# Four graph layers on one core: statistics of the second norm on ScalarE, a bank for source picks, weights' products moved

## The edit

ScalarE takes the statistics of tiles 2 and 3 of the second norm: its relu sums each row on the way, a second pass squares the difference from the mean and sums that, and four small steps write mean and variance; VectorE keeps tiles 0 and 1. The first round's source and destination picks go to bank 2 instead of bank 5, so z's turns, which write bank 5, no longer wait until VectorE has read the picks; that wait moves behind the turns. The four filling matmuls ahead of the turns go, and five others are added earlier in the program. The weights' products stand right behind the turns, ahead of the first step of the query product instead of behind it.

```diff
--- before.py
+++ after.py
@@ -243,7 +243,7 @@
             "out_done", "vector_order", "scalar_order", "pool_order", "consts", "tables",
             "eps_column", "ln_var", "ln_std", "ln_coef", "h_ready", "z_ready",
             "bias_top", "bias_turned", "bias_column", "bias_spread", "bias_low", "lows_mm", "lows_ready", "weights_exp", "turned", "t_ready",
-            "x_sums", "z_scalar", "w_hi", "pick_zeros", "meets_ready", "ranks_mm", "outer_ready", "outer_mm", "counts_ready", "ends_mm", "w_whole", "w_mixed", "t_vector", "ends_ready", "rounds_ready", "slots_ready", "slots_mm",
+            "x_sums", "z_scalar", "h_sums", "w_hi", "pick_zeros", "meets_ready", "ranks_mm", "outer_ready", "outer_mm", "counts_ready", "ends_mm", "w_whole", "w_mixed", "t_vector", "ends_ready", "rounds_ready", "slots_ready", "slots_mm",
             "picks_ready", "rows_ready", "picks_mm", "weights_mm", "weights_read", "round_steps", "built", "pair_mm", "pair_steps",
             "evacuated", "staged", "b_out0", "b_out1", "b_out2", "c2_in", "qkv_mm",
             "qkv_ready",
@@ -276,6 +276,10 @@
             return qkv_group[(6, 7)[n] if n < 2 else (n + 1) * NT - 1]
 
         assert qkv_end(LAST_V[0] - 1) + RING < NG - 1 and len(qkv_group) == (3 * NT - 1) * NT
+        def edges_of(r):
+
+            return bank[2 if type(r) is int else 5][:, 0:4 * SLOTS].rearrange("p (q b s) -> p q b s", q=2, b=2)
+
         chunk_w = bank[4][:, 0:2 * H * GROUP]
 
         def from_tables(b):
@@ -472,9 +476,22 @@
             act.wait_ge(S["scalar_order"], 1)
             ln_stds(0)
             act.wait_ge(S["ln_coef"], NT)
-            for t in range(NT):
+            for t in range(2):
                 nc.scalar.activation(h_sb[:, t, :], x_sb[:, t, :], ACT.Relu, bias=shift[:, t:t + 1],
                                      scale=rstd[:, t:t + 1]).then_inc(S["h_ready"], 1)
+            for t in (2, 3):
+                nc.scalar.activation(h_sb[:, t, :], x_sb[:, t, :], ACT.Relu, bias=shift[:, t:t + 1],
+                                     scale=rstd[:, t:t + 1], accum_out=x_sums[:, t - 2:t - 1]
+                                     ).then_inc(S["h_ready"], 1)
+            act.wait_ge(S["h_ready"], NT)
+            nc.scalar.activation(x_means[:, :], x_sums[:, :], ACT.Copy, scale=-1.0 / D).then_inc(S["h_sums"], 1)
+            act.wait_ge(S["h_sums"], 1)
+            for t in (2, 3):
+                nc.scalar.activation(z_sb[:, t, :], h_sb[:, t, :], ACT.Square, bias=x_means[:, t - 2:t - 1],
+                                     accum_out=x_squares[:, t - 2:t - 1]).then_inc(S["h_sums"], 1)
+            nc.scalar.activation(mv[:, 2:4, 0], x_means[:, :], ACT.Copy, scale=-1.0).then_inc(S["ln_var"], 1)
+            act.wait_ge(S["h_sums"], 3)
+            nc.scalar.activation(mv[:, 2:4, 1], x_squares[:, :], ACT.Copy, scale=1.0 / D).then_inc(S["ln_var"], 1)
             ln_stds(1)
             act.wait_ge(S["ln_coef"], 2 * NT)
             for t in (2, 3):
@@ -802,7 +819,7 @@
             def slot_columns(r, base, c):
 
                 dve.wait_ge(S["picks_mm"], r + 1)
-                of = bank[5][:, 0:4 * SLOTS].rearrange("p (q b s) -> p q b s", q=2, b=2)
+                of = edges_of(r)
                 step(base + 1, nc.vector.tensor_copy(picked[:, :, c], of[:, :, 0, c]))
                 held_wait(base)
                 step(base + 2, nc.vector.copy_predicated(picked[:, :, c], with_second(c, 2), of[:, :, 1, c]))
@@ -882,12 +899,9 @@
             settle()
             dve.wait_ge(S["pick_zeros"], 1)
             slot_table(0, 0, whole)
-            for t in (1, 2):
-                dve.wait_ge(S["h_ready"], t + 1)
-                moments(t, h_sb, "ln_var")
+            dve.wait_ge(S["h_ready"], 2)
+            moments(1, h_sb, "ln_var")
             slot_picks(0, whole)
-            dve.wait_ge(S["h_ready"], NT)
-            moments(3, h_sb, "ln_var")
             dve.wait_ge(S["bias_spread"], 1)
             nc.vector.tensor_scalar(bmax_all[:, 0:HP], bank[3][:, 0:HP], -1.0, W_SHIFT, ALU.mult, ALU.add
                                     ).then_inc(S["bias_low"], 1)
@@ -1375,9 +1389,10 @@
             pe.wait_ge(S["meets_ready"], 3)
             nc.tensor.matmul(bank[4][0:ET, 0:NBK], upto, meets, start=True, stop=True)
             nc.tensor.matmul(bank[4][0:ET, NBK:2 * NBK], downto, meets, start=True, stop=True).then_inc(S["ranks_mm"], 1)
-            keep_warm(7, 1)
+            keep_warm(7, 2)
             pe.wait_ge(S["bias_top"], 1)
             nc.tensor.transpose(bank[3][0:HP, P:2 * P], bmax[:, 0:HP], ident[:, :]).then_inc(S["bias_turned"], 1)
+            keep_warm(7, 2)
             pe.wait_ge(S["tables"], 6)
             pe.wait_ge(S["lows_ready"], 1)
             pe.wait_ge(S["outer_ready"], 1)
@@ -1387,7 +1402,7 @@
             nc.tensor.matmul(bank[4][0:NBK, SPAN:SPAN + 1], outer[:, 0, :], no_lane_c[0:ET, :], start=False, stop=True)
             nc.tensor.matmul(bank[4][0:NBK, SPAN + 1:SPAN + 2], outer[:, 0, :], lane_c[0:ET, :], start=True, stop=True
                              ).then_inc(S["outer_mm"], 1)
-            keep_warm(7, 3)
+            keep_warm(7, 4)
             pe.wait_ge(S["counts_ready"], 1)
             nc.tensor.matmul(bank[4][0:NBK, ENDS:ENDS + 1], before[0:NBK, 0:NBK], count, start=True, stop=True)
             nc.tensor.matmul(bank[4][0:NBK, ENDS + 1:ENDS + 2], upto[0:NBK, 0:NBK], count, start=True, stop=True)
@@ -1496,18 +1511,16 @@
             slot_tables(0, all_slots)
             keep_warm(7, 2)
             slot_edges(0, all_slots)
-            keep_warm(7, 4)
             pe.wait_ge(S["rows_ready"], 1)
-            pe.wait_ge(S["round_steps"], 3)
             for i, t in enumerate((0, 2, 1, 3)):
                 pe.wait_ge(*((S["z_ready"], t + 1) if t < 2 else (S["z_scalar"], t - 1)))
                 for c in range(NT):
                     last = nc.tensor.transpose(tile(bank[Z_BANKS[c]], t), tile(z_sb[:, t, :], c), ident[:, :])
                     if i == NT - 1:
                         last.then_inc(S["turned"], 1)
-            qkv_step(0)
+            pe.wait_ge(S["round_steps"], 3)
             first_weights()
-            for i in range(1, EARLY):
+            for i in range(EARLY):
                 qkv_step(i)
             held = choices(0, 2 * GROUP)
             pe.wait_ge(S["weights_read"], 1)
```

## The program it belongs to

```python
h = jnp.maximum(_layernorm(x, axis=-1), 0.0)
x = x + _L0_gnn_ref(h, edge_attr_8, ..., src, dst)

def _L0_gnn_ref(x, att_bias, ...):
    z = _ln(x, ln1_g, ln1_b)
    att = _sparse_attention(z, row_index, col_index, att_bias, ...)
...
def _sparse_attention(z, row, col, bias, Wq, bq, Wk, bk, Wv, bv, Wo, bo):
    q = (z @ Wq + bq).reshape(L, H, D)
    k = (z @ Wk + bk).reshape(L, H, D)
    v = (z @ Wv + bv).reshape(L, H, D)
    scores = jnp.einsum('ehd,ehd->eh', q[row], k[col]) * scale + bias
    m = jax.ops.segment_max(scores, row, num_segments=L)
    p = jnp.exp(scores - m[row])
...
```

## Baseline

| what | value |
|---|---|
| median of three runs | 394.52 us |
| the profiled execution | 393.12 us, span 391.6 us |
| TensorE (PE) busy | 371.8 us, 95% |
| VectorE (DVE) busy | 307.4 us, 78% |
| ScalarE (ACT) busy | 168.8 us, 43% |
| the chain that ended last | PE 73%, DVE 13%, ACT 5%, DMA 4%, issue 3% |

### Profiler output for the unedited kernel

How to read it: one execution, slowest core, us unless ns; L and a number is a source line. 1 busy time by engine, 2 the same in 40 slices (tenths; PEclk the granted TensorE clock), 3 DMA queues, 4 the chain that set the end, 5 groups by cost and what they waited for, 6 DMA issues and landing times.

```text
span 391.6 us, 5047 instructions
## 1 busy us (share of the span) xinstructions
PE 371.8 (95%) x1772; PEld 277.1 (71%) x1772; DVE 307.4 (78%) x659; ACT 168.8 (43%) x281; POOL 5.3 (1%) x25
## 2 busy tenths in 40 slices
PE   4999799999999999999999999999999999999994
PEld 2465455566657888887678788887588878787873
DVE  5878998999858789896877977599875777498346
ACT  5453576483124243244569533262364521135320
POOL 5000000000000000000000000000000000000000
PEclk9999999999999999999999999999999999999999
DMA  6602444353135000067300412300510041000002
GB/s 230 262 0 55 125 153 158 126 165 114 49 101 195 2 2 2 2 214 291 140 3 0 142 74 59 155 2 1 172 44 0 0 143 74 0 2 0 0 7 102
DMA packets 16360, 32.92 MB, mean 84 GB/s; under 512 B 1360, under 2 KB 1488, under 8 KB 16336
## 3 DMA queue, kind: packets, MB, share of 16 engines
q1 hardware_dynamic: 15744, 32.25, 23.8%
q10 hardware_dynamic: 592, 0.36, 0.3%
HBM read 21.07 MB, written 1.05 MB: 56 GB/s over the span
## 4 chain that ended last, share of the span: by engine, by line
PE 73%; DVE 13%; ACT 5%; DMA 4%; issue 3%; ACTq 1%; SPq 1%; DVEq 0%
PE acc L1482 8%; PE bank L1464 8%; PE bank L1575 7%; PE bank L1338 6%; PE bank L1339 6%; PE bank L1319 4%; PE acc L1319 4%; PE acc L1339 4%; PE acc L1338 4%; PE bank L1560 3%; PE acc L1546 3%; DMA big<-z_sb 2%; DVE big_rounded L675 2%; PE acc L1296 2%; PE bank L1296 2%
## 5 line engine op out<-in xcount | busy, mean ns | idle before, releaser
L1482 PE MATMUL acc<-wide_rounded,c_rounded 128*126 128x512 f32 x168 | 50.3, 439 | 2.5 <-ACT acc L511 2.5
L1482 PEld LDWEIGHTS acc<-wide_rounded,c_rounded 128*126 128x126 f32 x168 | 30.7, 186 | 19.7 <-issue 14.1
L815 DVE TENSOR_SCALAR wide_rounded<-iota_f,picked 128x512 fp32r<-128x512 f32 x84 | 36.0, 480 | 2.9 <-PE acc L1482 2.9
L506 ACT COPY z_sb<-acc 126x512 f32<-126x512 f32 x37 | 21.6, 585 | 35.7 <-PE acc L1482 21.9
L530 ACT ACTIVATE wide<-wide,low_col 128x512 f32<-128x512 f32 x32 | 21.3, 716 | 32.9 <-DVE low_col L973 32.8
L1575 PEld LDWEIGHTS bank<-v_sb,big 128*128 128x128 f32 x256 | 29.7, 192 | 4.7 <-issue 4.3
L648 DVE TENSOR_TENSOR wslot_rounded<-wslot,wide_rounded 128x512 fp32r<-128x512 f32 x24 | 16.2, 688 | 21.3 <-ACT wslot L416 21.3
L1575 PE MATMUL bank<-v_sb,big 128*128 128x65 f32 x256 | 31.6, 277 | 0.0
L1464 PE MATMUL bank<-t_sb,wslot 128*128 128x512 f32 x64 | 29.3, 593 | 0.7 <-DVE t_sb L904 0.7
L675 DVE TENSOR_TENSOR big_rounded<-big,big_rounded 128x1024 fp32r<-128x1024 f32 x24 | 29.1, 1222 | 0.5
L821 DVE TENSOR_TENSOR c_rounded<-row_bc,wslot_rounded 128x1008 fp32r<-128x1008 bf16 x21 | 25.2, 1201 | 0.1
(11 more groups left out here) (338 smaller groups left out, 779.1 us busy)
## 6 DMA issues: line engine op xcount, KB each, us to landing
big<-z_sb SPq DMA_DIRECT2D x36, 252.0 KB
big<-in_w SPq DMA_DIRECT2D x4, 2048.0 KB, 7.9
x_sb<-in_x SPq DMA_DIRECT2D x8, 256.0 KB, 4.8
big<-in_w_3t SPq DMA_DIRECT2D x2, 1024.0 KB, 7.2
row_bc<-in_rows SPq DMA_DIRECT2D x7, 256.0 KB, 6.6
wslot<-in_wq SPq DMA_DIRECT2D x1, 1024.0 KB, 8.5
wslot<-in_wk SPq DMA_DIRECT2D x1, 1024.0 KB, 10.4
wslot<-in_wv SPq DMA_DIRECT2D x1, 1024.0 KB, 12.4
```

The costliest lines, as they stand in the source:

```text
L506: nc.scalar.copy(stage[0:BROWS, b % STAGES, :], a).then_inc(S["staged"], 1)
L815: nc.vector.tensor_scalar(hot_ring[:, u, k, :], iota_f[:, :], picked[:, 0, s0 + k:s0 + k + 1], None, ALU.is_equal)
L1482: last = nc.tensor.matmul(to, st_ring[:, u, 2 * k + a, :, :].rearrange("p w k -> p (w k)"), hot_ring[:, u, k, :], start=False, stop=False, ...
```

## A guess before measuring

TensorE's chain of waits was taken to bound the start: shorter waits and no four fillers put the pairs near 29.1 instead of 31.81, 2.7 us less, other fillers costing perhaps 0.1. Forecast 391.8 us, range 390.0 to 393.6.

## Timing with the edit

Run time stayed within half a per cent, down by 0.39%.

The changed kernel takes 392.33 us against 393.74 us of the kernel before (medians); the ratio is 0.9961, with a 95% interval of 0.9947 to 0.9975. That is 1.4 us less, where the sum of the prediction came to 2.7 us less. One of the twenty executions of the changed kernel is a slow one (468.57 us at a mean granted clock of 0.757); it counts in the median and not in the ratio, and the median of the other nineteen is 392.19 us. The profiled execution took 391.62 us, its span is 390.1 us (391.6 before).

The account below looks back on a forecast made before the run.

Parts of the forecast that it names:

- z would start about 1.1 us earlier: Second norm: without the last tile's moments on VectorE, z starts near 16.65 instead of 17.74, about 1.1 us earlier.
- its root: ScalarE's square root in the second norm, which z waits for: forecast done near 15.6 us.
- the two squares and the small steps: ScalarE before its square root: two squares at about 0.76 us, four small steps at about 0.30, estimated 2.7 us.
- The exponentials would end near 20.75: The exponentials behind z end near 20.75 us instead of 21.85; the weights' products then wait only for them.
- The term that was mis-sized: z's turns on TensorE, freed of the picks and four fillers (1.82 us): from about 17.8 to 20.6 us.
- The weights' products 2.26: TensorE's weights' products start near 20.8 us, behind the exponentials, and take 2.26 us.
- the early steps 5.2: Early query and key products on TensorE, all twelve passes together: about 5.2 us, against 4.29 for ten.
- the zeroing 0.86 us: The zeroing on TensorE just before the first edge pairs: 0.86 us, with pairs then starting near 29.1.
- What is won before the pairs would shift the rest as a whole: Nothing touched by the change returns until the end, so time won before 31.81 us, forecast 2.7, shifts everything behind it.
- The strongest way to the other side: Without four fillers TensorE's clock rises later; weights' and early products at half pace add 3 us or more; slower 0.07.

## Looking back

### Why the direction and the range were right, and half of the gain was missing

The prediction was 391.8 us, 2.7 us less than before; the medians are 392.33 and 393.74 us, 1.4 us less (ratio 0.9961, interval 0.9947 to 0.9975). A gain of 0.39 per cent is within the half per cent to which the prediction gave 0.25, and it held "faster" likelier (0.68). That the time itself came within about 0.5 us of the forecast is in part luck: the sum started from 394.52 us, the median of three executions, and over twenty the kernel before has 393.74. The main cause of the gain: the start of the edge pairs (the 20 groups of products into the accumulators) moved forward by 2.12 us in the two traces. A stretch in which TensorE was granted half its clock took 0.64 us of it back before the sixth group of pairs. That is shown for these two traces; what share of the missing gain it has in the medians is not shown, because the mean clock of the kernel before is lowered as well, in 19 of 29 executions.

- **z would start about 1.1 us earlier, since ScalarE has time for two tiles' statistics.** Right: z started at 16.82 and not at 17.74, though the first loads landed 0.35 us later in that execution. That its root was ready at 15.49 (forecast 15.6) is in part luck: the two squares and the small steps took 2.0 us (13.11 to 15.09) and not the 2.7 of the sum, which had four small steps at 0.30 where there are three at 0.19 to 0.20, and ScalarE's relus ended at 12.98 and not at 12.54.
- **The exponentials would end near 20.75 and release the weights' products.** They ended at 20.93, but the turns (sixteen transposes of z) ended at 21.41 and released them. The term that was mis-sized is the turns: forecast 2.8 us, from a chain row that held 14 of the 16; they took 3.30 us, at about half the pace of later ones (0.206 us each, 0.11 for a turn of the same size in the attention).
- **The weights' products 2.26, the early steps 5.2, the zeroing 0.86 us.** Measured 2.26, 5.15 and 0.86. So the pairs started at 29.69 and not at 29.1: 0.35 us from the later loads, the rest from the turns. From a common mark in both traces, four small matmuls behind the first loads, the gain was 2.47 us (19.72 against 17.25). Two more traces, of the same two kernels with fillers added only behind this point, gave 19.21 and 18.16; so at the start the gain varies with the execution, from 1.05 to 2.47 us by the pair taken.
- **The parts need each other.** The sum had them together and never said so. ScalarE's statistics alone gave a ratio of 1.0000 (0.9982 to 1.0018), because the fillers and the first query step still stood ahead of the weights. Bank, fillers and order without the statistics gave 1.0000 as well (0.9978 to 1.0021): the turns then waited 0.67 us for z, and turns and weights' products took 1.41 us longer at a slower pace. That the wait caused the slower pace is not shown.
- **What is won before the pairs would shift the rest as a whole.** This is the step that failed. In the third group TensorE stands for 1.67 us, and 0.41 more, until copies of an earlier block have landed. Behind it the changed kernel's clock was at 0.50 (1.2 GHz) from 42 to 44 us and four products took 2.07 us instead of 1.20; that cost 1.40 us up to the fourth group, of which 0.76 came back because a later wait for copies, in the fifth group, fell away. With the stand filled by matmuls that nobody reads, the clock stayed at 1.00 (2.4 GHz), the lead was 1.72 us at the start of the pairs and 1.80 at the sixth group, and the kernel took 391.38 us against 393.97 (ratio 0.9933, interval 0.9908 to 0.9958, which overlaps that of the change alone). The same filling in the kernel before brought nothing (0.9999, 0.9983 to 1.0016). Grouped by mean clock, the change is 2.5 us faster at 0.998 or more (two executions against ten of the kernel before) and 1.7 us at 0.990 to 0.992 (nine against sixteen); so nearly the forecast gain comes out where no clock was lost, though two executions are few, and where the clock fell is seen in the profiled executions alone. The Trainium skill, page "TensorE: Matmul & The Clock Gate", section "HAM oscillation — how this bites in real kernels", tells of this mechanism: a wait for DMA lets the clock gate fall back, and the work behind it starts at half rate. The trace of the change agrees, with 0.50 granted behind a stand that a copy had caused; the trace of the kernel before does not, with 1.00 behind an equally long one.
- **The strongest way to the other side was that without the four fillers the clock rises too late and the weights' products run at half pace.** It did not happen in the profiled execution of the change (2.26 us for the eight). It did in part in two others: 2.87 us with the later stand filled, where the code is the same up to there, and 3.32 us with the statistics back on VectorE. The loss was 0.6 and 1.1 us, not the 3 us feared. So the trace of the change is the luckier one of the two of this code. In the kernel before the weights' products took 2.26 us in both traces, and the pace changed in the turns ahead of them: 14 of them took 2.77 us in one trace and 2.26 in the other. The same page of the Trainium skill, section "What's actually happening", says that the gate knows two rates, half and full, and that activity releases it; the rows show these two, a filling matmul at 0.455 us and one of the same shape at 0.215.

What stays open: why the clock fell behind this stand in two of the four traces in which it was not filled. The stand was equally long in both kinds (1.65 to 1.70 us), and one of the two that fell started its pairs at 31.75, where the kernel before, which didn't fall, started at 31.81. So the place of the pairs in time doesn't explain it. Both traces that fell have the new bank, fillers and order, both that didn't have the old ones. Executions with a mean clock of 0.998 or more are rarer with the new ones, too: 2 of 29 against 14 of 39 with the old ones, the stand unfilled in all. What in them does it was not tried. Where the kernel before loses clock in its 19 executions below 0.998 is not known; filling its stand gained it at most 0.7 us by the interval.

### What to carry to other kernels

A gain ahead of a stage that stands for a DMA is only safe if the stage keeps its clock: look at the granted clock window by window behind each stand, in the new trace as well as in the old one, and at the mean clock of every timed execution, of both kernels, before the missing time is looked for in the change itself. A mean clock also counts what lies behind TensorE's last product, so it doesn't say where the clock fell. Where several engines feed one matmul, each of two changes alone can bring nothing that is measured, and both together 1.4 us; take the sum along the chain, with what becomes the next wait, not part by part. And count from a common mark behind the first loads when starts in two traces are compared: the mark moved by 0.87 us between the six traces here. Even from the mark, the same code differed by up to 0.91 us.

### What the runs showed of the hardware that was not expected

The clock also fell near the end of the kernel while TensorE was busy all the time. Ahead of the last products stand eight matmuls with a single row each; in the trace of the kernel before with the stand filled the clock falls behind them, with no idle time at all (first the timeline's last of the eight and two of its rows behind it, then the windows):

```profile
374.17 0.38 PE L1715 MATMUL acc<-k_t_rounded 1*128 1x512 f32 x1
374.48 1.19 PE L1319 MATMUL acc<-big_rounded,wide_rounded 128*128 128x512 f32 x4
...
376.25 0.63 PE L1338 MATMUL acc<-big_rounded,wide_rounded 128*128 128x512 f32 x1
```

```profile
374.00:375.00 1.00, 1.00 (x5) 1.00 0.05 16
375.00:376.00 1.00, 1.00 (x5) 0.82 0.00 0
376.00:377.00 1.00, 1.00 (x4) 0.50 0.00 0
```

The change with its stand filled shows the same at 373.9 us, and in the other four profiled executions it didn't happen. That the single rows are the cause was not tried.
